# The receptance part of the mixer's sum and the last output addition on GpSimd instead of VectorE

### What does this kernel compute?

```python
xx = _ln(x, ln1_g, ln1_b); xs = _shift(xx)
k = einsum('tbc,oc->tbo', xx * time_mix_k + xs * (1 - time_mix_k), Wk)
v = einsum('tbc,oc->tbo', xx * time_mix_v + xs * (1 - time_mix_v), Wv)
r = sigmoid(einsum('tbc,oc->tbo', xx * time_mix_r + xs * (1 - time_mix_r), Wr))
...
y = clip(einsum('bsi,oi->bso', x, w) * scale + bias, -100, 100)
x = x + y
```

### What was edited?

The sum of the mixer's inputs is split: VectorE adds keys and values (1024 elements), GpSimd adds the receptance part (512 elements) in a step of its own after `add_x1` and ahead of `first`, and TensorE's receptance product waits for that. The clip stays on VectorE, and the addition of x to it becomes GpSimd's last step of the round. The first hunk of the diff, which declares the semaphores `mixr` and `bound`, is left out.

```diff
@@ -1606,6 +1606,15 @@
                 past(pool, f["x"], i - 1)
                 g.tensor_tensor(xb[:], fo[:], row["L1_xattn_b2"], ALU.add).then_inc(e["xb"], 1)
 
+            def add_receptance(t):
+                pool.wait_ge(d["mA"], t + 1)
+                past(pool, d["mB"], t - 1)
+                g.tensor_tensor(mix[:, 2], mix[:, 2], mixB[:, (t + 1) % 2, 2], ALU.add).then_inc(d["mixr"], 1)
+
+            def add_output(p):
+                pool.wait_ge(f["bound"], p + 1)
+                g.tensor_tensor(ob, ob, x_of(p), ALU.add).then_inc(f["ob"], 1)
+
             def add_x1(t):
                 pool.wait_ge(d["x1"], t + 1)
                 pool.wait_ge(d["h"], t + 1)
@@ -1632,6 +1641,7 @@
                 g.memset(heads[DH * hd:DH * hd + DH, hd, :], 1.0).then_inc(d["init"], 1)
                 pool.wait_ge(d["init"], 7 + hd)
             first(1)
+            add_receptance(0)
             for n in range(B + 4):
                 t, c, i, p = n, n - 1, n - 3, n - 4
                 if 0 <= p < B:
@@ -1655,8 +1665,12 @@
                 if t < B:
                     rstd(d["ag2"], L2, d["rs2"], t, (d["n2"],))
                     add_x1(t)
+                if t + 1 < B:
+                    add_receptance(t + 1)
                 if t + 2 < B:
                     first(t + 2)
+                if 0 <= p < B:
+                    add_output(p)
 
         @block.vector
         def _(dve):
@@ -1710,7 +1724,7 @@
             def add_mix(t):
                 dve.wait_ge(d["mA"], t + 1)
                 past(dve, d["mB"], t - 1)
-                v.tensor_tensor(mix[:], mix[:], mixB[:, (t + 1) % 2], ALU.add).then_inc(d["mix"], 1)
+                v.tensor_tensor(mix[:, 0:2], mix[:, 0:2], mixB[:, (t + 1) % 2, 0:2], ALU.add).then_inc(d["mix"], 1)
 
             def difference(t):
                 dve.wait_ge(d["kp"], t + 1)
@@ -1898,9 +1912,7 @@
 
             def bounded(p):
                 dve.wait_ge(f["z"], p + 1)
-                chained(v.tensor_scalar(ob, ob, 100.0, -100.0, ALU.min, ALU.max))
-                settled()
-                v.tensor_tensor(ob, ob, x_of(p), ALU.add).then_inc(f["ob"], 1)
+                v.tensor_scalar(ob, ob, 100.0, -100.0, ALU.min, ALU.max).then_inc(f["bound"], 1)
 
             def sign_and_scale():
                 sign = w["sign"][:]
@@ -2024,6 +2036,7 @@
 
             def mixes_B(t):
                 past(act, d["mix"], t - 1)
+                past(act, d["mixr"], t - 1)
                 affine(mixB[:, t % 2], p_T, scaleB, biasB, 3, 0, d["mB"])
 
             def channel_mixes_A(t):
@@ -2263,6 +2276,7 @@
                 mixed(1, p_K[:, 2:4]).then_inc(d["vp"], 1)
 
             def receptance_D(n, t):
+                pe.wait_ge(d["mixr"], t + 1)
                 latest(pe, (f["xf"], n - 4), (d["x1"], n - 1))
                 mixed(2, p_Y).then_inc(d["rp"], 1)
```

More of the change, by code:

```diff
@@ L1489, in mixing_and_state_space @@
         row = {n: rowb[n][:].unsqueeze(1).to_broadcast([P, 2, D]) for n in ROWS}
-        d = semaphores(nc, ctx, "D", "init cols ag1 rs1 rsD h n1 T1 mA mB mix kp vp rp diff val gate r4 r123 ppn ex "
+        d = semaphores(nc, ctx, "D", "init cols ag1 rs1 rsD h n1 T1 mA mB mix mixr kp vp rp diff val gate r4 r123 ppn ex "
                        "num den inv rw state op x1 ag2 rs2 n2 xx1")
@@ L1495, in mixing_and_state_space @@
                        "fo0 fo1 Up tAB Y yp Yr xt ag3 rs3 n3 T3 n3T gp00 gp01 gp10 gp11 g00 g01 g10 g11 ffp xb")
-        f = semaphores(nc, ctx, "Ef", "sign xf ag4 rs4 Xb x ag6 rs6 h6 T6 h6T zp z ob out")
+        f = semaphores(nc, ctx, "Ef", "sign xf ag4 rs4 Xb x ag6 rs6 h6 T6 h6T zp z bound ob out")
         step = semaphores(nc, ctx, "Es", "dve pool act masks")
```

### What does the profiler show before the change?

One profiled execution on the slowest core, in us unless ns is written; L12 is line 12 of the kernel. 1 busy time (PEld: TensorE's weight loads), 2 busy tenths in 40 slices (PEclk: granted clock), 3 DMA queues, 4 the chain that ended last, 5 costly groups with the idle time before them and its releaser, 6 DMA issues.

```text
span 1835.7 us, 28009 instructions
## 1 busy us (share of the span) xinstructions
PE 1612.4 (88%) x8632; PEld 1320.7 (72%) x8632; DVE 1281.1 (70%) x4254; ACT 913.8 (50%) x1948; POOL 649.7 (35%) x1005
## 2 busy tenths in 40 slices
PE   6799999997599999945779999999999999998775
PEld 3577777776489999844647877877777877776544
DVE  2477777766247666323568989899989898987752
ACT  1344444442142222225646776666777666763331
POOL 1122232223101101134335665666665556552111
PEclk9899999998699999977879999999999999999877
DMA  9992000000796566651000000000000000000000
GB/s 259 289 289 74 13 18 13 12 13 23 262 297 199 155 204 186 196 193 46 6 7 1 7 13 12 13 12 6 7 12 12 13 6 7 1 6 7 7 6 12
DMA packets 145165, 133.68 MB, mean 73 GB/s; under 512 B 24742, under 2 KB 130679, under 8 KB 144763
## 3 DMA queue, kind: packets, MB, share of 16 engines
q1 hardware_dynamic: 128011, 110.00, 19.9%
q10 hardware_dynamic: 13936, 13.50, 2.3%
q0 software_dynamic: 3072, 8.39, 1.4%
HBM read 82.98 MB, written 48.89 MB: 72 GB/s over the span
## 4 chain that ended last, share of the span: by engine, by line
PE 33%; DVE 17%; issue 2%; ACT 2%; POOL 1%; DMA 0%; POOLq 0%; ACTq 0%; DVEq 0%
PE E_pY L2303 6%; PE E_pK L2293 5%; PE E_pK L2252 4%; PE E_pS L2354 3%; DVE E_wk L1811 3%; PE E_pY L2401 2%; PE E_pY L2240 2%; DVE E_m L1804 2%; PE E_pT L2234 2%; PE E_pU L2363 2%; PE E_pY L2372 2%; PE E_pY L2252 2%; DVE E_st L1676 1%; PE E_pU L2391 1%; DVE E_am L1828 1%
## 5 line engine op out<-in xcount | busy, mean ns | idle before, releaser
L1290 ACT ACTIVATE F_uT<-F_puT,F_b 128x128 f32<-128x128 f32 x312 | 88.0, 371 | 203.4 <-PE F_puT L1347 139.5
L1560 POOL TENSOR_SCALAR E_var<-E_mv 128x2 f32<-128x2 f32 x80 | 43.4, 543 | 322.4 <-DVE E_mv L1680 321.1
L1347 PEld LDWEIGHTS F_puT<-F_hT,F_W 128*128 128x128 f32 x1248 | 148.4, 196 | 11.0 <-DVE F_hT L1085 9.0
L1347 PE MATMUL F_puT<-F_hT,F_W 128*128 128x128 f32 x1248 | 150.2, 280 | 6.5 <-DVE F_hT L1085 6.5
L1360 PE MATMUL F_py<-C_W,F_uT 128*128 x624 | 141.2, 379 | 0.6 <-DVE C_shared L1097 0.6
L1360 PEld LDWEIGHTS F_py<-C_W,F_uT 128*128 128x128 f32 x624 | 115.5, 190 | 15.1 <-issue 1.0
L2391 PE MATMUL E_pU<-E_xT,E_W 128*128 128x256 f32 x512 | 119.1, 387 | 7.5 <-ACT E_hid L2149 4.9
L2303 PE MATMUL E_pY<-E_Wcv,E_hid 128*128 128x256 f32 x512 | 116.7, 382 | 4.9 <-issue 2.5
L2303 PEld LDWEIGHTS E_pY<-E_Wcv,E_hid 128*128 128x128 f32 x512 | 94.9, 190 | 29.2 <-issue 17.6
L2401 PE MATMUL E_pY<-E_W,E_hid 128*128 128x256 f32 x512 | 115.6, 379 | 0.0
L2391 PEld LDWEIGHTS E_pU<-E_xT,E_W 128*128 128x128 f32 x512 | 99.2, 194 | 22.7 <-ACT E_hid L2149 5.7
(11 more groups left out here) (423 smaller groups left out, 4161.3 us busy)
## 6 DMA issues: line engine op xcount, KB each, us to landing
F_W<-in_L_ffn_W SPq DMA_DIRECT2D x39, 1024.0 KB, 5.8
sorted_x<-zero SPq DMA_DIRECT2D x8, 4096.0 KB, 31.6
C_W<-in_L_ffn_W ACTq DMA_DIRECT2D x8, 1024.0 KB, 8.5
F_xs<-sorted_x SPq DMA_DIRECT2D x39, 128.0 KB, 2.8
F_b<-in_L_ffn_b SPq DMA_DIRECT2D x39, 128.0 KB, 3.1
sorted_y<-C_shared ACTq DMA_DIRECT2D x39, 128.0 KB, 3.0
out<-E_tB SPq DMA_DIRECT2D x16, 256.0 KB, 2.1
X<-in_x SPq DMA_DIRECT2D x3, 1024.0 KB, 11.6
```

The costliest lines, as they stand in the source:

```text
L1290: last = nc.scalar.activation(uT[:, i % 2, f, :], p_uT[:, i % 2, half, (f % 4) * P:(f % 4 + 1) * P], ACT.Gelu, bias=b1[:, i % 2, f:f + 1])
L1347: last = nc.tensor.matmul(p_uT[:, i % 2, half, (f % 4) * P:(f % 4 + 1) * P], W1[:, i % WB, kb, f * P:(f + 1) * P], hT[:, i % 2, kb, :], st ...
```

### How long did it take before?

| | before |
|---|---|
| time, median of 3 (lowest to highest) | 1833.57 us (1831.49 to 1834.3) |
| profiled execution, its span | 1837.4 us, 1835.7 us |
| PE busy | 1612.4 us, 88% |
| VectorE (DVE) busy | 1281.1 us, 70% |
| ScalarE (ACT) busy | 913.8 us, 50% |
| GpSimd (POOL) busy | 649.7 us, 35% |
| mean granted TensorE clock | 0.943 of full speed |

### What happened to the run time?

The kernel now needs 0.80% more time.

| | before | after |
|---|---|---|
| time, median of 5 (lowest to highest) | 1834.3 us (1831.49 to 1839.56) | 1852.64 us (1847.88 to 1855.75) |
| ratio to before, 95% interval | | 1.0080 (1.0056 to 1.0105) |
| profiled execution's span | 1835.7 us | 1852.7 us |
| VectorE (DVE) busy | 1281.1 us | 1282.0 us |
| GpSimd (POOL) busy | 649.7 us | 675.6 us |

The changed kernel is slower by 0.56 to 1.05%, that is 10 to 19 us; the two medians differ by 18.3 us. The profile books the time for which an instruction is held up as its busy time.

What follows compares the result with a forecast made beforehand. The prediction took TensorE as nearly always busy, waiting only for VectorE's averaging at the averaged attention's turn. It summed 1833.6 + 15.0 + 0.6 = 1849.2 us and predicted 1849 us, range 1834 to 1852 us.

Steps and rivals of the forecast that it cites:

- Which side of VectorE's list lies on the path: Steady round: only VectorE's list up to the averaging, for which TensorE waits at the averaged attention's turn, sets the time.
- the 1.26 us saved behind it: Mixer sum (some 0.57 us) and output addition (0.69 us) leaving VectorE: only lengthens an idle time, counted as nothing.
- Who keeps whom out: At the averaging's masked multiplication: if GpSimd's receptance sum comes first by a few hundredths, the multiplication waits for it.
- a slower kernel: Whole kernel: slower by over 0.2%, chance 0.62; within 0.2% had 0.26, faster by over 0.2% had 0.12.
- The size of a collision: Masked multiplication of 0.80 us waits for GpSimd's whole receptance addition, about 1.15 us, ahead of TensorE's turn.
- The number 13: TensorE's waits for VectorE's averaging in 700 us, taken as the count of collisions: 13 x 1.15 = 15.0 us.
- The last output addition: At the very end of the kernel: costs 1.27 us on GpSimd instead of 0.69 us, 0.6 us more.
- The sum: Whole kernel: 1833.6 us plus 15.0 us of collisions plus 0.6 us at the end, 1849.2 us.

### Why was the forecast right in its direction and size, and where its terms were off?

**The main cause.** The receptance sum on GpSimd starts 0.07 us before the masked multiplication of the attention's averaging on VectorE, and holds it up: 1.84 us instead of 0.80 us in 13 rounds, 13.6 us in all. TensorE already waited for that averaging before the change, so each round became 1.05 us longer (54.85 to 55.9 us). Three runs show it. With the receptance sum alone on GpSimd the kernel took 1848.7 us, beside 1837.5 us of the kernel before, and the round 55.91 us. With the output addition alone it took 1840.7 us, beside the same 1837.5 us, and the multiplication 0.80 us. With both moved additions kept, but the receptance sum held until 0.11 us behind the multiplication's start, it took 1836.6 us beside 1838.6 us before (ratio 1.0001, 0.9974 to 1.0029).

**Which side of VectorE's list lies on the path.** The forecast said that only what comes ahead of TensorE's turn of the averaged attention counts, and that the 1.26 us saved behind it become idle time. In the steady rounds that held to the hundredth: the idle time ahead of the film product went from 0.84 to 2.10 us. In the first two rounds it did not hold: there TensorE waits for the mixer sum itself, and that wait fell from 9.4 to 8.3 us. The forecast had counted this, 1.1 us in all, as nothing.

**Who keeps whom out.** The forecast read the exclusion from the gate's multiplication, which took 1.64 us instead of 0.69 us beside a GpSimd multiplication, and guessed that GpSimd would come first, where in the kernel before the step ahead of the new sum ended 0.04 us before the masked multiplication began. It came first by 0.07 us. The forecast gave a slower kernel a chance of 0.62, and that side came out by luck: with a start 0.18 us later nothing would have been lost. In the Trainium skill, "SBUF — State Buffer", section "Who interferes with whom", a VectorE instruction with two SBUF inputs contends with a GpSimd instruction that reads SBUF, and the order of issue decides who blocks. The traces agree: with the sum 0.07 us ahead the multiplication took 1.84 us and the sum 1.26 us, with the sum 0.11 us behind 0.80 us and 1.81 us, each in all 13 rounds to within 0.02 us.

**The size of a collision.** The forecast let the multiplication wait for the whole addition, about 1.15 us, without its working; its rows give 1.27 - 0.04 = 1.23 us. It measured 1.05 us: with 1.19 us of the sum still to run, the multiplication ended 0.66 us after it and not its full 0.80 us. The gate's multiplication had shown the same before the change: of the GpSimd multiplication beside it 1.10 us were left, and it took only 0.95 us longer. Over 13 rounds that is 13.6 us in place of 15.0 us. The number 13 was right by chance: it was the count of TensorE's waits between 1000 and 1700 us, of which one had no sum beside it, while one collision lay ahead of that stretch.

**The last output addition.** 0.6 us at the very end were forecast. The instruction went from 0.69 to 1.26 us, and the trace shows the delay: VectorE's last addition of the bias, two steps ahead of it, began 16.01 us later than before (1827.66 to 1843.67 us), the issue of the last store 16.62 us later (1829.57 to 1846.19 us).

**The sum.** 15.6 us were forecast. The ratio of 1.0080 on 1833.6 us is 14.7 us, the medians differ by 18.3 us, and the measured median of 1852.64 us lies 0.6 us above the top of the stated range. That the total came so near is partly chance, since besides the mis-sized collision there are terms that the forecast didn't have: 1.4 us of a lower TensorE clock behind one early turn, and some 3 us that the first and last joint rounds gained.

**What the forecast left out.** It gave the output addition no price inside the rounds. In the changed kernel that addition holds up the mask's bias on VectorE, 0.99 us instead of 0.19 us in ten rounds; behind it VectorE used to wait about 0.5 us for ScalarE, which took up most of the delay, and TensorE didn't wait for it. With the output addition alone on GpSimd it met a multiplication instead (1.10 us instead of 0.48 us), and the rounds were 0.33 us longer. So that nothing came of it in the changed kernel hangs on where the addition happened to fall.

### What carries over to other kernels?

Before work is moved from VectorE to GpSimd, look in the timeline at which VectorE instructions with two SBUF inputs run where the moved one will land, and which of them an engine waits for (the mask's bias, which reads a single 8-bit tile, was held up too): here 1.27 us of work off the path cost 1.05 us on it, 13 times. What decides is who starts first, so the cure can be another place (4.26 us earlier, beside VectorE's statistics and maxima, the same sum held up nothing in a steady round, though `add_x1`, pushed back by it, met the multiplication in one early round), or a start a tenth of a microsecond later. A saving counted only ahead of the point where TensorE waits; behind it, 1.26 us a round showed up as 1.26 us of idle time.

### What did the runs show of the hardware beyond that?

- VectorE's mask bias (one SBUF input of 8-bit integers, no second tensor) was held up by a GpSimd addition as well: 0.99 us instead of 0.19 us. The last of the film's sums, which reads one of its tiles from PSUM, took 0.41 us in both kernels, though the output addition began beside it.
- In one kernel a slightly longer pause of TensorE went with a lower clock. With a step on GpSimd that delayed the sum by some hundredths of a microsecond, TensorE paused 1.89 to 1.92 us at 11 turns; behind nine of them the clock then fell from 2.4 to 1.2 GHz for a while (0.72 of full speed over 6 us), and each such round lost 1.7 us, 15 us in all: that kernel, at 1864.5 us, was the slowest of all. In the changed kernel the steady rounds with pauses of 1.84 to 1.87 us, and one of 2.16 us, kept the full clock, and behind an early pause of 2.80 us it was 0.75 over 6 us. But with the receptance sum alone on GpSimd it stayed at 1.00 behind a pause of 2.81 us, and with the small step behind one of 2.85 us. So the length of the pause alone doesn't sort these rounds; what does stays open.
